# Four-layer graph network: the scale product of the second layer's node rows on another engine, and a new order of the stage

### What does this kernel compute?

```python
# second layer, rows at edges
xw = h @ W
out = jax.ops.segment_sum(xw[src] * (edge_attr @ edge_w), dst, num_segments=n) + b
# third layer
h = _layer_norm(h, ln1_g, ln1_b)          # (h - mu) * rsqrt(var + eps) * g + b
h_skip = h
h2 = h_att.reshape(n, H * D) @ W_hr + b_hr + h_skip
h2 = _layer_norm(h2, ln2_g, ln2_b)
out = jax.nn.elu(h2 @ W_si + b_si) + h2
# between the layers
h = jnp.maximum(_layernorm(x, axis=-1), 0.0)
# fourth layer
return jax.nn.relu(gcn_conv(x, edge_index, W, b))
```

### What was edited?

The argument `gain_on_pool` of the second layer's `NodeOuts` turns from True to False, so that step `O_GAIN` is issued by VectorE instead of GpSimd. All numbers in the stage's `AT` are replaced, which gives every engine another order of steps and other distances between them.

```diff
--- before.py
+++ after.py
@@ -1610,7 +1610,7 @@
             def sems(name):
                 return [sem(f"{name}{h}") for h in range(U)]
 
-            outs = NodeOuts("l1n", phase, ctx, 0, groups, (0, 2, 4), True)
+            outs = NodeOuts("l1n", phase, ctx, 0, groups, (0, 2, 4), False)
             xin = bufs("xin", [P, EW, C])
             xe = bufs("xe", [P, EW, C])
             nrm = bufs("nrm", [P, EW, C])
@@ -1640,12 +1640,12 @@
                 sem(n) for n in ("guessed", "guessed2", "newton_link", "newton2_link"))
             block = ctx.enter_context(nc.Block())
 
-            AT = dict(INDEX=0.000, GATHER=0.837, LOAD=2.121, STATS=0.350, NORM=1.076, TURN=1.380, RELU=1.255, XW=1.658,
-                      EWC=1.544, AGG=1.672, BACK=2.140, X2=2.071, ST=3.874, NORMS2=2.133, N2=3.956, ST2=5.954,
-                      GUESS=0.923, REFINE=0.914, GUESS2=2.339, REFINE2=2.813, O_LOADN=1.113, O_LOADX=1.324, O_GAIN=0.333,
-                      O_H2=0.000, O_STATSH=0.098, O_ROOTH=1.117, O_NORMH=0.752, O_TURNH=1.478, O_YT=1.286, O_Z=1.754,
-                      O_Y=1.804, O_EXPZ=1.920, O_ELU=2.047, O_X3=2.155, O_STATS3=2.161, O_ROOT3=3.590, O_NORM3=3.157,
-                      O_ST3=5.493, O_TURN3=3.760, O_RELU3=3.973, O_OUT3=4.332, O_OUT=4.308, O_STO=7.513)
+            AT = dict(INDEX=0.469, GATHER=1.563, LOAD=0.962, STATS=0.760, NORM=1.212, TURN=1.380, RELU=1.391, XW=1.444,
+                      EWC=1.651, AGG=1.894, BACK=1.843, X2=2.155, ST=2.394, NORMS2=2.707, N2=3.601, ST2=4.936,
+                      GUESS=0.868, REFINE=1.539, GUESS2=2.641, REFINE2=3.693, O_LOADN=0.011, O_LOADX=0.758, O_GAIN=0.000,
+                      O_H2=0.636, O_STATSH=0.667, O_ROOTH=2.202, O_NORMH=1.205, O_TURNH=1.361, O_YT=1.438, O_Z=1.558,
+                      O_Y=2.057, O_EXPZ=1.812, O_ELU=2.301, O_X3=2.670, O_STATS3=2.708, O_ROOT3=3.619, O_NORM3=3.190,
+                      O_ST3=3.251, O_TURN3=3.240, O_RELU3=3.242, O_OUT3=3.631, O_OUT=4.639, O_STO=5.181)
 
             @block.sync
             def _(sp):
```

### Where does the old version spend its time?

How to read it: one execution, slowest core, us unless ns; L and a number is a source line. 1 busy time by engine, 2 the same in 40 slices (tenths; PEclk the granted TensorE clock), 3 DMA queues, 4 the chain that set the end, 5 groups by cost and what they waited for, 6 DMA issues and landing times. The chain is left out here.

```text
span 4055.3 us, 61747 instructions
## 1 busy us (share of the span) xinstructions
PE 2925.0 (72%) x15479; PEld 1966.6 (48%) x15479; DVE 3159.2 (78%) x7435; ACT 2684.5 (66%) x6291; POOL 2442.0 (60%) x2371
## 2 busy tenths in 40 slices
PE   3777773588786788888886888888882999633333
PEld 2444441456564555655654555555551677423232
DVE  5999996799997899999996677777775899533333
ACT  3888983588886787878785788888882687400000
POOL 4777771677776666666663544454440444577777
PEclk9999996788877899999998999999996899755555
DMA  4777774799886456656654566666663777533332
GB/s 125 244 251 241 250 241 132 213 279 282 289 284 214 153 195 199 193 187 197 204 187 146 172 203 204 204 204 204 204 202 118 237 270 266 177 116 121 116 114 81
DMA packets 375619, 803.03 MB, mean 198 GB/s; under 512 B 94711, under 2 KB 99432, under 8 KB 375472
## 3 DMA queue, kind: packets, MB, share of 16 engines
q1 hardware_dynamic: 315288, 712.03, 51.5%
q0 software_dynamic: 56448, 88.63, 8.8%
q10 hardware_dynamic: 3768, 1.08, 0.1%
HBM read 448.43 MB, written 356.25 MB: 198 GB/s over the span
## 5 line engine op out<-in xcount | busy, mean ns | idle before, releaser
L614 POOL DMA_INDIRECT l_xin<-t_n,l_index x588 | 622.5, 1059 | 493.7 <-DVE l_index L607 261.3
L614 POOL DMA_INDIRECT l_xin<-in_x_dram,l_index x392 | 450.9, 1150 | 168.8 <-issue 109.6
L2302 ACT ACTIVATE l_hT<-ps 128x1024 f32<-128x1024 f32 x49 | 50.2, 1024 | 484.3 <-PE ps L2317 484.3
L614 POOL DMA_INDIRECT l_xin<-t_x,l_index x196 | 213.0, 1087 | 205.7 <-DVE l_index L607 159.3
L1534 POOL DMA_INDIRECT row_map<-edge_row,scat_i x196 | 210.5, 1074 | 173.7 <-POOLq L81 106.3
L565 POOL TENSOR_TENSOR l2b_small<-l2b_small,half 128x4 f32<-128x4 f32 x98 | 98.6, 1006 | 299.0 <-DVE l2b_small L553 299.0
L1539 POOL DMA_INDIRECT smap_i<-row_map,src_i x196 | 219.0, 1118 | 71.6 <-issue 65.7
L620 POOL DMA_INDIRECT out_dram<-l_res,l_index x196 | 205.7, 1050 | 64.2 <-issue 56.4
L2316 PE MATMUL ps<-ident,l_xin 128*128 128x128 f32 x196 | 84.6, 431 | 186.3 <-DMA l_xin<-t_n,l_index 186.3
L2323 PE MATMUL ps<-w,l_total 128*128 128x128 f32 x392 | 100.8, 438 | 162.5 <-DVE l_total L2345 162.5
L2341 DVE TENSOR_TENSOR_SCAN l_agg<-l_same,l_agg,l_hT 128x512 f32<-128x512 f32 x48 | 61.6, 1284 | 196.2 <-ACT l_hT L2302 196.2
(11 more groups left out here) (389 smaller groups left out, 10005.0 us busy)
## 6 DMA issues: line engine op xcount, KB each, us to landing
l0n_x<-in_x_dram SPq DMA_DIRECT2D x49, 512.0 KB, 5.4
hd_e<-l_hT SPq DMA_DIRECT2D x98, 256.0 KB, 2.0
t_x<-l0n_x SPq DMA_DIRECT2D x49, 512.0 KB
t_n<-l0n_n SPq DMA_DIRECT2D x49, 512.0 KB
l0m_x<-in_x_dram SPq DMA_DIRECT2D x49, 512.0 KB, 7.4
t_x<-l0m_x SPq DMA_DIRECT2D x49, 512.0 KB
t_n<-l0m_n SPq DMA_DIRECT2D x49, 512.0 KB
l1n_n<-t_n SPq DMA_DIRECT2D x49, 512.0 KB
```

The source lines that it names most:

```text
L614: g.indirect_dma_start(out=dst[:, w, :], out_offset=None, in_=table, in_offset=bass.IndirectOffsetOnAxis(ap=index[:, w:w + 1], axis=0), bo ...
```

### How fast was the old version?

| | us |
|---|---|
| median of 3 runs | 4075.92 (4067.34 to 4080.38) |
| profiled execution, its own time | 4056.97 |
| its span | 4055.3 |
| VectorE (DVE) busy | 3159.2 (78%) |
| TensorE (PE) busy | 2925.0 (72%) |
| ScalarE (ACT) busy | 2684.5 (66%) |
| GpSimd (POOL) busy | 2442.0 (60%) |

### What did the forecast say?

VectorE was taken as the limit of the second layer's stage, busy 667.21 of 700 us. 15 us from the move and 5 from smaller gaps gave 20 off 4076: 4056 us, range 4030 to 4087.

### Did it help?

The edit cost 2.5% of the run time.

The kernel after takes 4166.94 us (median of 4 runs, 4165.87 to 4170.0) against 4075.1 us before (4 runs): a ratio of 1.0251, with a 95% interval of 1.0223 to 1.028. It is slower by 92 us. 4056 us was predicted, with 4030 to 4087 as the range.

A forecast was written before the change was run, and what follows sets the result against it.

The forecast's parts named there:

- The move: Second layer's stage: VectorE sheds 1.5 us a slot standing under GpSimd's product, adds 1.23; 15 us less over 49 slots.
- the loop from OUT to BACK and X2: Second layer's stage, VectorE and TensorE: estimated 17 us a slot, under 17.5; gaps may shrink 0.1 us a slot, 5 us.
- The counter-case: Loop through OUT, BACK, X2 or shorter INDEX-to-STATS distance makes VectorE wait 0.6 us a slot more, 4090 us.
- A chance of 0.16 for slower: Whole kernel: slower by over 0.3%; beside it 0.62 for faster by over 0.3% and 0.22 for within 0.3%.

### Why was the prediction wrong?

The measured time is 4166.9 us (ratio 1.025), and a gain of 20 us, to 4056 us, had been forecast.

**The main cause.** The new order closes a loop between TensorE and VectorE that has no slack at the clock TensorE is granted. Each engine works its steps in a fixed order. On VectorE, OUT (which reads the last product of an older group out of PSUM, TensorE's output buffer) now stands behind X2 (the residual of the rows at edges). X2 waits for BACK, TensorE's step that turns the scanned sums back, which it does behind all its products. And TURN3, TensorE's transposes ahead of these products, waits for OUT, because it writes the part of PSUM that OUT reads. At full clock this loop takes about 17 us, less than the slot of before (17.33). But the 16 matmuls of each of its two products, Z and OUT3, took up to 3.78 us at half clock instead of 2.05 at full. In the new order 39 of 68 such products, from 1400 to 2100 us, took over 3 us, where it had been 6 of 78. Slots with neither slow took 18.0 us on average, with one 19.4, with both 21.2. Over the stage the slot went from 17.33 to 19.44 us, 101 us over 48 steps. A second, longer path stands close behind this loop, the gather with its shorter distance; it is judged below.

Two cuts of the loop show it. With OUT put ahead of X2 on VectorE, the low clock stayed (0.83) and the stage went from 1022.9 to 949.5 us (4165.0 to 4088.1 us in all), against the same kernel without that edit; in both, the copy of the gather's indices (INDEX) stood first on VectorE. With TURN3 put behind TURN on TensorE instead (and RELU3 behind RELU on ScalarE), the low clock went too (0.94), and the kernel took 4082.5 us instead of 4166.9, 1.006 of the kernel before instead of 1.025; the stage fell by 68 of the 107 us that it had grown.

**The move: right in its mechanism and in the work that it saves.** The prediction said that VectorE pays for GpSimd's product by standing under it, and that taking over the product costs it less than that. A VectorE operation whose median was 168 ns had a longest of 2345 ns before and of 169 after. The forecast was 15 us of work less. With the move alone, in the old order, the kernel took 4023.8 us against 4060.7, 37 us (0.8%) faster. VectorE's work fell by 0.27 us a slot, as forecast (0.3), and its idle time by another 0.2. The stage itself became 28 us shorter; the rest of the difference between the two traces lay ahead of it and behind it, where nothing was changed. The Trainium skill, "SBUF — State Buffer", "Who interferes with whom", states that a VectorE instruction with two SBUF inputs and a GpSimd one that reads SBUF exclude each other, the second one blocking fully; the trace agrees: one such VectorE operation, started at 1738.02 us, lasted 2.07 us, to within 0.02 us of the end of the GpSimd product that had started at 1737.72 and lasted 2.35.

```profile
1737.72 2.35 POOL L1039 TENSOR_TENSOR l1n_u<-l1n_n,g1rows 128x1024 f32<-128x1024 f32 x1 [0.56 <-DMA l1n_n<-t_n]
1738.02 2.07 DVE L548 SCALAR_TENSOR_TENSOR l1n_small<-l1n_st,unit 128x8 f32<-128x8 f32 x1
```

**The step that failed: the loop was seen, and its length was taken at one clock.** The prediction named the loop from OUT to BACK and X2, estimated it at 17 us, called that a little under the slot of then, and put 0.1 us a slot of idle time down as won. (It took that slot at 17.5 us, from 40 in 700 us; by the first and last product it was 17.33.) VectorE's idle time instead rose by 2.6 us a slot, from 0.8 to 3.4. The length was right at full clock: one slot gives 16.95 us (18.31 with a wait of 1.36 us that comes from the gather), and with INDEX first three slots with both products fast took 16.6 to 16.8. But Z and OUT3 take 4.67 and 4.54 us at a granted clock of 0.50, against 2.51 and 2.58 at full clock, which makes the loop 21.3 us. In the kernel before, TensorE stood idle for 2.7 us a slot and VectorE waited for BACK only 0.9 us in 700, so a slow product cost little. The second thing that the prediction did not have is how often the clock would be low: the new order took the granted clock from 0.94 to 0.84, with a wait of 1.2 us for RELU in every slot that had been 0.3. The traces of the kernel before, with 6 slow products of 78, did not show that this would come.

**The counter-case: right in kind, too small.** It named this loop and the shorter distance for the gather, and gave them 0.6 us a slot, 4090 us. They took 2.1 us. The gather was the second limit, not the first: putting INDEX first changed nothing alone (4165.0 us), and with TURN3 late it took the stage from 942.6 to 899.4 us, about the 903.6 us of before.

**The chances.** A chance of 0.16 for slower rested on VectorE being the limit after as before. An order with every number replaced makes new loops, and 17 us beside 17.3 was too little distance for that trust.

**What stays open.** With INDEX first in both, cutting the loop by OUT's place took 4088.1 us and by TURN3's place 4045.7. Whether these 42 us come from TensorE's wait for RELU, from the clock (0.83 against 0.96) or from OUT waiting for OUT3 at its earlier place was not separated. Why the clock falls in one slot and not in the next, with the same waits before it, is not shown either. The new order with the product on GpSimd took 4927.9 us; a loop over SyncE's queue sets it, and that run does not isolate the order.

### What carries over to other kernels?

A change of order is judged by its loops: write down, for each engine, the order of a slot; follow each wait to its source until the chain closes; and add the durations once at full clock and once with TensorE's products at the low clock the trace shows. Here a loop of 17 us at full clock stood beside a slot of 17.3, and it was 21.3 us at low clock. Take an engine change and an order change apart: here the first was worth 0.8% (ratio 0.992), and the second cost 3.3% on top (1.025 against 0.992), which only a run of the first alone shows. An idle wait that shrinks when a step is moved has proved nothing until the slot shrinks too: one fell from 59.2 to 7.5 us, and another grew from 45.9 to 111.3.

### What did the hardware show that was not expected?

- TensorE fell to half its clock in a stage in which it was busy for 599 of 700 us. In one slot it had waited 1.24 us, was then busy for 2.84 of 4.00 us with another wait of 1.15, ran 2.1 us of products at full clock, and then 9.2 us at 0.50. In another slot the same waits (1.52 and 1.23 us) were followed by full clock. Where TURN3 fills the wait for RELU, the mean clock was 0.94 to 0.96; in the three kernels that have the product on VectorE and keep that wait in the new order, 0.80 to 0.84. Cutting the loop did not bring the clock back: with OUT ahead of X2 it was 0.83.
- The exclusion of GpSimd and VectorE seems to work the other way too. GpSimd's normalisation of 128x128 (L1024, into `l1n_nh`) had a median of 452 ns and a longest of 457 before; after, with the product on VectorE, it is 1158 and 2477 ns. No engine is shown waiting for it. In the old order with the product on VectorE it stays at 448 and 451 ns, so it depends on what meets what.
